# Regrouped softmax chunks at the end of a history pass, and identity products of other lengths, in a six-stage attention kernel

**Profile.** How to read it: one execution, slowest core, us unless ns; L and a number is a source line. 1 busy time by engine, 2 the same in 40 slices (tenths; PEclk the granted TensorE clock), 3 DMA queues, 4 the chain that set the end, 5 groups by cost and what they waited for, 6 DMA issues and landing times. The chain is left out here.

```text
span 895.9 us, 21679 instructions
## 1 busy us (share of the span) xinstructions
PE 843.2 (94%) x8828; PEld 683.6 (76%) x8828; DVE 631.3 (70%) x1289; ACT 549.8 (61%) x952; POOL 104.1 (12%) x116
## 2 busy tenths in 40 slices
PE   3999999999999999987989989999999999999988
PEld 3988888888888888856786963677777777778776
DVE  2655657777777777689963449999999999992253
ACT  1777778688697787783821110367777767778521
POOL 1232222222222222210000000000000000000000
PEclk9999999999999999998979999999999999999988
DMA  3476576567657756618608969969888798715100
GB/s 130 142 201 201 160 219 158 175 173 220 183 177 191 197 167 178 178 37 183 267 1 118 164 128 159 212 134 205 189 182 217 162 198 212 149 75 189 51 1 7
DMA packets 93004, 140.85 MB, mean 157 GB/s; under 512 B 8036, under 2 KB 83302, under 8 KB 92072
## 3 DMA queue, kind: packets, MB, share of 16 engines
q1 hardware_dynamic: 92904, 139.45, 61.5%
HBM read 87.07 MB, written 52.36 MB: 156 GB/s over the span
## 5 line engine op out<-in xcount | busy, mean ns | idle before, releaser
L1416 ACT ACTIVATE prob<-bank 128x1024 f32<-128x1024 f32 (+1 forms) x200 | 191.0, 1005 | 73.8 <-PE bank L1012 73.0
L1908 DVE TENSOR_REDUCE unit_max<-bank 128x1 f32<-128x512 f32 (+1 forms) x350 | 221.3, 676 | 18.4 <-PE bank L988 16.6
L648 PE MATMUL bank<-hc_high,w_high 128*128 128x256 f32 x392 | 115.9, 296 | 8.6 <-POOL hc_low L1476 8.4
L1573 DVE SCALAR_TENSOR_TENSOR normed<-bank,b_centered,rstd_wide 128x256 f32<-128x256 f32 x196 | 85.5, 478 | 48.2 <-ACT rstd_wide L1241 48.2
L1012 PEld LDWEIGHTS bank<-q_stack,k_stack 64*128 64x128 f32 x1568 | 102.6, 187 | 12.5 <-issue 3.8
L648 PE MATMUL bank<-hc_high,w_low 128*128 128x256 f32 x392 | 111.3, 284 | 0.0
L648 PE MATMUL bank<-hc_low,w_high 128*128 128x256 f32 x392 | 111.0, 283 | 0.0
L1012 PE MATMUL bank<-q_stack,k_stack 64*128 64x128 f32 x1568 | 103.0, 268 | 3.7 <-issue 1.5
L1027 PE MATMUL bank<-prob,vals 128*32 128x128 f32 x3136 | 106.4, 276 | 0.0
L988 PE MATMUL bank<-k_stack,q_max 64*128 64x512 f32 (+1 forms) x400 | 98.8, 489 | 2.8 <-DVE unit_max L1908 2.7
L1234 ACT ACTIVATE square<-bank,b_centered 128x256 f32<-128x256 f32 x196 | 81.6, 473 | 26.4 <-PE bank L648 26.4
(11 more groups left out here) (326 smaller groups left out, 1329.9 us busy)
## 6 DMA issues: line engine op xcount, KB each, us to landing
k_stack<-k_scratch SPq DMA_DIRECT2D x112, 336.0 KB, 6.5
k_scratch<-k_high SPq DMA_DIRECT2D x98, 256.0 KB, 3.6
vals<-v_scratch SPq DMA_DIRECT2D x8, 1666.0 KB, 9.5
v_scratch<-vst SPq DMA_DIRECT2D x12, 1088.0 KB, 9.7
hc_raw<-in_ctx_t SPq DMA_DIRECT2D x49, 256.0 KB, 3.1
k_scratch<-k_low SPq DMA_DIRECT2D x49, 256.0 KB, 3.5
w_ffn<-in_l SPq DMA_DIRECT2D x4, 1920.0 KB, 14.6
w_l<-in_l SPq DMA_DIRECT2D x6, 603.0 KB, 5.7
```

Of the source, the lines that this page charges most:

```text
L648: last = nc.tensor.matmul(out_ap, lhs, rhs, start=(n == 0), stop=(n == len(pairs) - 1))
L1416: A(prob[:, e % NPB, :, 0:width], bank[:, at:at + 2, 0:width], ACT.Exp).then_inc(c_exp, 1)
L1573: V.scalar_tensor_tensor(out=normed[:, n // 2 % 2, c, at:at + CH], in0=bank[:, 2 * b + half, (c % 2) * CH:(c % 2 + 1) * CH], scalar=b_cent ...
L1908: V.tensor_reduce(unit_max[:, s % 2, u, hh:hh + 1], bank[:, at[hh], 0:width], AX_X, ALU.max, negate=True).then_inc(c_red, 1)
```

**Old kernel.**

| what | value |
|---|---|
| median of 3 runs | 900.52 us (898.42 to 900.85) |
| the profiled execution: time, span | 897.66 us, 895.9 us |
| busy: TensorE, VectorE, ScalarE, GpSimd | 94%, 70%, 61%, 12% of the span |
| TensorE, VectorE, ScalarE busy, 240 to 300 us (chunk loop) | 60.00, 42.43, 47.49 of 60 us |
| VectorE busy, 396 to 404 and 404 to 416 us (behind the loop) | 7.93 of 8, 11.69 of 12 us |
| TensorE and VectorE busy, 535 to 566 us (first maxima) | 29.83 and 28.19 of 31 us |
| granted clock 862-866, 866-868, 868-876, 876-878, 878-880 us | 1.00, 0.85, 0.50, 0.59, 1.00 |
| ScalarE's first table load | at 12.79 us, 1.28 us long |

**Computes.**

```python
# stage 1: a softmax over a history of 12,544 rows
eh = gelu(layernorm(history @ hist_W + hist_b) * g + b)          # 12544 x 512
aw = softmax(gelu(eh @ ctx_W1 + b1) @ ctx_W2 + b2, axis=rows)    # 12544 x 1
cc = sum(eh * aw, axis=rows)                                     # 512
...
# stage 4: attention of 128 tokens to the same 12,544 rows, 16 heads
kp = vp = history @ Wq.T + bq
x = x + softmax(q @ kp.T / 4) @ vp @ Wo.T + bo
...
# stage 5: retention over the 128 tokens
scores = (q @ k.T) * decay
y = scores @ v                                                    # 16 heads of 16
x = x + gelu(ff) @ w_ff + (silu(x @ w_gated) * groupnorm(y)) @ w_proj
# stage 6: a low-rank feed-forward layer
```

**Patch.**

1. The identity products between the first maxima (`stay_awake_wide`) are 256 columns long where they were 384; those in the first step of stage 4's pipeline stay at 384.
2. ScalarE begins with an activation that loads the GELU table.
3. In retention, 7 identity products are put ahead of the scores and 5 behind them.
4. Chunks 32 to 39 form two groups of four where they formed one of eight. ScalarE takes the exponentials of groups behind chunks 15, 23, 31, 39, 43 and 47 (before: 15, 23, 31, 39, 47). VectorE forms two pieces per chunk of group 3 in chunks 40 to 43, then the first five of the two new groups.
5. Behind the loop, the last chunk's keys and values and the exponential of group (40, 44) come earlier in the order of each engine.

```diff
-GROUPS = [(8 * g, 8 * g + 8) for g in range(5)] + [(40, 44), (44, 48), (48, 49)]
+GROUPS = [(8 * g, 8 * g + 8) for g in range(4)] + [(4 * g, 4 * g + 4) for g in range(8, 12)] + [(48, 49)]
-STEADY = 5
+STEADY = 6
+VISITS = {15: 0, 23: 1, 31: 2, 39: 3, 43: 4, 47: 5}
...
             mean_square(NCH - 1)
             weight_hidden(NP - 3, 0)
             spread_rstd(NCH - 1)
+            values_turn(NCH - 1)
             weight_hidden(NP - 3, 1)
...
-            values_turn(NCH - 1)
             weight_hidden(NP - 1, 0)
...
-            def stay_awake_wide(at):
+            def stay_awake_wide(at, n):
-                nc.tensor.matmul(bank[:, at, 0:3 * P], ident, const[:, 0:3 * P], start=True, stop=True)
+                nc.tensor.matmul(bank[:, at, 0:n * P], ident, const[:, 0:n * P], start=True, stop=True)
...
                 if m > 0:
-                    stay_awake_wide(6)
+                    stay_awake_wide(6, 2)
                 maximum(m)
...
                     if exps[0] == 0:
-                        stay_awake_wide(SUM_BANK)
+                        stay_awake_wide(SUM_BANK, 3)
...
+            stay_awake(7, 7)
             act_s.wait(pe, "kT5")
...
             pe_s.done(last, "scores5")
+            stay_awake(5, 4)
...
+            A(table_now[:, :], ones[:, :], ACT.Gelu)
             high_part(0)
             high_part(1)
...
-                if n + 1 < NCH and (one_past or two_past):
+                if one_past or two_past:
                     keys_full(n)
...
             feature_pair(NCH + 1)
+            values_copy(NCH - 1)
             hide_act(NP - 3)
+            weights(STEADY)
             feature_pair(NCH + 2)
             feature_pair(NCH + 3)
-            keys_full(NCH - 1)
             hide_act(NP - 2)
-            values_copy(NCH - 1)
-            weights(STEADY)
             hide_act(NP - 1)
             weights(STEADY + 1)
...
+            def sums_in(n):
+                group, piece = divmod(n - 2 * GC, GC)
+                if group < 3:
+                    return [(group, piece)] if group >= 0 else []
+                if n < 5 * GC + 4:
+                    return [(3, 2 * piece), (3, 2 * piece + 1)]
+                return [(4, piece - 4)] if n < 6 * GC else [(5, 0)]
...
             variance(NCH - 1)
-            weighted_sum(left[0][0], *left[0][1])
+            weighted_sum(STEADY - 1, *left[0])
             normalise(NCH - 1, 0)
             normalise(NCH - 1, 1)
+            keys_parts(NCH - 1)
             logit(NP - 4)
-            for group, p in left[1:5]:
-                weighted_sum(group, *p)
+            for p in left[1:]:
+                weighted_sum(STEADY - 1, *p)
             logit(NP - 3)
-            for group, p in left[5:]:
-                weighted_sum(group, *p)
+            for p in pieces_of(STEADY):
+                weighted_sum(STEADY, *p)
             logit(NP - 2)
-            keys_parts(NCH - 1)
-            for p in pieces_of(STEADY)[0:2]:
-                weighted_sum(STEADY, *p)
             logit(NP - 1)
-            for p in pieces_of(STEADY)[2:]:
-                weighted_sum(STEADY, *p)
```

More of the change, by code:

```diff
@@ L1267, in values_copy @@
                   bank[:, 7, :].rearrange("p (t h d) -> p t h d", t=2, h=H), ACT.Copy).then_inc(c_vc, 1)
+            A(table_now[:, :], ones[:, :], ACT.Gelu)
             high_part(0)
             high_part(1)
-            def group_before(n):
-                group = (n - GC - 7) // GC
-                return group if (n - GC - 7) % GC == 0 and 0 <= group < STEADY else None
             def feature_pair(n):
@@ L1284, in _ @@
                     hide_act((n - 7) // 2)
-                one_past, two_past = (group_before(n - past) is not None for past in (1, 2))
-                if 1 <= n and group_before(n - 2) is None and group_before(n - 3) is None:
+                one_past, two_past = (VISITS.get(n - past) is not None for past in (1, 2))
+                if 1 <= n and VISITS.get(n - 2) is None and VISITS.get(n - 3) is None:
                     keys_full(n - 1)
@@ L1305, in _ @@
                     feature_pair(n - 1)
-                if n + 1 < NCH and (one_past or two_past):
+                if one_past or two_past:
                     keys_full(n)
-                if group_before(n) is not None:
-                    weights(group_before(n))
+                if VISITS.get(n) is not None:
+                    weights(VISITS.get(n))
                 else:
@@ L1583, in logit @@
                     dve.wait_ge(h_ws, pieces_before((i // GP - 1) * GC))
-                    dve.wait_ge(h_gm, i // GP - 1)
+                    dve.wait_ge(h_gm, sum(hi <= (i // GP - 1) * GC for lo, hi in GROUPS))
                 V.tensor_scalar(logits[:, gb, at:at + width], bank[:, 6, 0:width], v_hist["b2"], None, ALU.add,
@@ L1623, in _ @@
                     logit((n - 8) // 2)
-                group, piece = divmod(n - 2 * GC, GC)
-                if 0 <= group:
+                sums = sums_in(n)
+                if sums:
                     dve.wait_ge(h_rs, n)
+                for group, piece in sums:
                     weighted_sum(group, *pieces_of(group)[piece])
@@ L1638, in _ @@
                     spread_x("xn1")
-            left = [(STEADY - 1, p) for p in pieces_of(STEADY - 1)[NCH - 2 * GC - GC * (STEADY - 1):]]
+            left = pieces_of(STEADY - 1)[1:]
             variance(NCH - 1)
-            weighted_sum(left[0][0], *left[0][1])
+            weighted_sum(STEADY - 1, *left[0])
             normalise(NCH - 1, 0)
             normalise(NCH - 1, 1)
+            keys_parts(NCH - 1)
             logit(NP - 4)
-            for group, p in left[1:5]:
-                weighted_sum(group, *p)
+            for p in left[1:]:
+                weighted_sum(STEADY - 1, *p)
             logit(NP - 3)
-            for group, p in left[5:]:
-                weighted_sum(group, *p)
+            for p in pieces_of(STEADY):
+                weighted_sum(STEADY, *p)
             logit(NP - 2)
-            keys_parts(NCH - 1)
-            for p in pieces_of(STEADY)[0:2]:
-                weighted_sum(STEADY, *p)
             logit(NP - 1)
-            for p in pieces_of(STEADY)[2:]:
-                weighted_sum(STEADY, *p)
             gs = group_stats
```

**Predicted.** VectorE or TensorE's clock was taken to set the path in three places; 2.8 (history pass) + 1.7 (first maxima) + 2.7 (retention), about 7 us, gave 900.5 to 893.5 us, range 889.5 to 898.0.

**Effect.** Change in run time: -1.2%.

| | before | changed |
|---|---|---|
| median | 900.72 us (898.42 to 903.25, 5 runs) | 888.16 us (886.27 to 897.42, 5 runs) |
| ratio, 95% interval | | 0.9881 [0.9846, 0.9916] |
| the same kernel once more, on another occasion | 898.91 us (17 runs) | 891.35 us (887.10 to 895.45, 6 runs) |
| ratio of those, 95% interval | | 0.9905 [0.9881, 0.9928] |
| the profiled execution: time, span | 897.66 us, 895.9 us | 897.42 us, 895.6 us |

By the medians the change is faster by 12.6 us on the first occasion and by 7.6 us on the second; the recorded ratios, which are not the quotients of the medians, give 10.7 and 8.5 us. The first median lies 1.3 us under the forecast range, the second inside it. The profiled execution of the changed kernel is its slowest; the other four took 886 to 890 us. Its trace therefore shows both what the change saves and what can be lost again.

What follows compares the result with a forecast made beforehand.

Steps and rivals of the forecast that it cites:

- End of the history pass: Behind the chunk loop: four of seven sums leave VectorE's queue, about 4.6 us, less 1.3 and 0.5; net 2.8 us.
- Early table load: At ScalarE's start: the early GELU load replaces the one at 12.79 us; under 0.3 us either way.
- First maxima: Stage 4's first maxima: TensorE's step falls to about 0.99 us, VectorE takes over at 1.19; 24 steps give 1.7 us.
- Retention: Around retention's scores: at full clock the transposition could come 4 us earlier; counted 2.7 us, as the clock may fall.
- The way to be slower: Chunks 40 to 47: doubled sums and table visit delay TensorE 1.5 us in each of four; 904.5 us, slower 0.03.

**Why the prediction was right in kind and too small.**

**Main cause.** The change takes separate waits out of the path, and the largest gain in the profiles is TensorE's full clock in retention: the weightings (scores times values) there take 3.64 instead of 7.01 us, and the stretch from the last copy of the attention's result to the layer norm of stage 6 takes 34.6 instead of 38.7 to 40.4 us. Alone, the identity products around retention's scores gave a ratio of 0.9961 [0.9932, 0.9990], about 3.5 us; the regrouped history pass 0.9966 [0.9937, 0.9995], about 3.1 us; both together with the early table load 0.9920 [0.9890, 0.9950], 7.2 us. By these times alone the first two can't be told apart. The short identity products between the first maxima shorten that stretch by 3.2 us (37.7 to 34.5), but what of it reaches the time is not resolved: the whole change took 890.4 us (median of 11 runs) and with the long products put back 891.7 us (8 runs). Measured were 10.7 and 8.5 us on two occasions (by the ratios, 0.9881 and 0.9905), against a forecast of 7 (900.5 to 893.5 us, range 889.5 to 898.0). The direction was right, and the first median, 888.16 us, lies just under the range. That the sum came near is partly luck: retention and the table load were put too low, the history pass a little too high, and the first maxima were also put too low but did not bring their whole gain into the time.

**End of the history pass: forecast 2.8 us, found 2.4.** The reading was that VectorE's queue of 1.14 us sums sets the end and loses four sums, 4.6 us, with 1.8 us given back. From the last mean square of the chunks to the copy that ends the pass the kernel before needed 29.25 us and the regrouped one 26.83. So 2.2 us of the 4.6 were given back where 1.8 were forecast. VectorE has new waits for logits and for an exponential (with only the short products taken back 1.03, 0.20, 0.67 and 0.47 us, where the kernel before had one of 0.50 us for logits), and there are small gaps between them. The 0.5 us forecast for the extra table visit in the loop did not appear: from its first mean square to its last the loop takes 362.85 us with and without the regrouping. In the changed kernel's first profile the clock was 0.79 from 396 to 404 us and the same stretch took 28.2 us; in its second profile, at full clock, 26.8. In the old order the clock was at half for 6.8 us in one profile and 10.2 us in three, and the stretch took 29.2 to 29.3 us in all four. So now that VectorE has no backlog, TensorE's clock seems to count here, where it did not before.

**Early table load: forecast under 0.3 us, found 1.3 to 1.5.** This term was put at almost nothing. The prediction looked only at the first load, at 12.79 us, which the early one replaces. It overlooked that a load for GELU followed at 39.83 us, while the loop was still filling, and held ScalarE's keys back so that TensorE waited 1.29 us. With the early load this wait is gone and the loop takes 361.3 to 361.4 us in three profiles instead of 362.8 in five. Of the other parts only the regrouping touches the loop, and alone it left the loop at 362.85 us. The load was never run alone, so its effect on the whole time was not measured. The Trainium skill, "ScalarE: Activation LUTs", section "What ACT_TABLE_LOAD costs", puts a switch of tables at a load of 1283 ns and a drain of 1380 ns. The traces here agree on the load, 1.28 us. No drain shows around it: in the kernel before an activation ends at 39.82 us, the load runs from 39.83 to 41.11, and the next activation starts at 41.13.

**First maxima: forecast 1.7 us, found 3.2 in the stretch and no sure gain in the time.** That TensorE's step of 1.27 us set the pace, and that VectorE would take over, was right; TensorE's new step was 1.06 us where 0.99 was forecast. The mis-sized term is VectorE's own pace: 1.13 us was found where 1.19 was forecast, because the 1.22 us that one reduction is busy overlap with its neighbour's when nothing is waited for. What the forecast missed is the end of the stretch. TensorE gets ahead of VectorE there and then has nothing to do for 1.40 us, and behind that pause the clock can fall. With the short products alone the kernel took 902.9 us against 899.7, and in its profile the granted clock was 0.50 from 566 to 568 us, 3 us behind the pause. With six more identity products in the pause it took 895.6 against 898.9, and the clock stayed at 1.00 in the profile. The fall does not always follow: both profiles of the changed kernel have the same pause, and the clock stayed at 1.00 for 12 us or more behind it. What comes there is a second stop, of 1.45 and 1.74 us, in the middle of a group of score products that waits for nothing. After the stop the clock was 0.50 up to 594 us in one profile and the pipeline took 288.3 us; in the other it recovered within 6 us and the pipeline took 282.9. Without this stop it took 278.5 to 281.5.

The stop fits a wait of TensorE for its own instructions. All eight profiles have one transfer of the instruction queue at this point, 1.09 to 1.12 us long. In the six profiles without the stop it landed 1.4 to 4.5 us before the fourth group of 16 score products, the one with the stop, began; in the two with the stop it landed 0.9 and 1.4 us after the group had begun, and TensorE went on 1.3 to 1.5 us after the landing. DMA moved 383 and 331 GB/s around the stops (means over 572 to 576 us), but the transfer itself was no longer than elsewhere. Why it came late there, and whether the short products are the reason, was not tried.

**Retention: forecast 2.7 us, found 4.0 to 5.8 when the clock holds.** The mechanism was right: before, TensorE paused 1.2 and 0.9 us around the scores and the clock stood at 0.50 from 868 to 876 us; with the pauses filled and the clock at 1.00 the weightings take 3.64 instead of 7.01 us and the next products 1.97 instead of 3.42. The forecast worked out 4 us and then cut it to 2.7, for fear that products of 16 columns would let the clock fall anyway. In three of four profiles with the new products it did not, and the stretch is 34.6 us each time. In the fourth it fell, with no idle time of TensorE in front of the weightings, and the stretch is 39.4; what let it fall there is open. Without the products it is 38.7 to 40.4 us in four profiles, with 10.2 to 13.6 us at half clock, so the kernel before was profiled in one of its better cases. So the mis-sized step is the cut from 4 to 2.7 us; in the time the products alone gained 3.5 us.

The Trainium skill, "TensorE: Matmul & The Clock Gate", section "What's actually happening", says that the array's clock has a full and a half rate, set by how busy the array has been recently. The traces here agree on the two rates: stretches stand at 1.00 or 0.50 (2.4 or 1.2 GHz), and values between them (0.85 from 866 to 868 us) stand next to stretches of both. That recent activity sets the rate fits the falls behind the pauses around the scores; the fall in retention with these pauses filled, in one profile of four, shows that TensorE without idle time was not enough there.

**The way to be slower.** The doubled sums and the additional table visit in chunks 40 to 47 were feared to hold TensorE up by 1.5 us in each of four chunks. They did not: the loop is not a tenth of a microsecond longer with the regrouping alone.

**What one profile can hide.** The two first profiles differ by only 0.3 us, and from them the change would seem worth nothing. Their parts say otherwise: 2.5, 3.2 and 4.0 us gained at the history pass, the first maxima and retention, 9.2 us lost in the pipeline and 0.6 us in stages 1 to 3, which leaves 0.1 us longer up to the last layer norm; behind it 0.4 us are gained. Stages 1 to 3, whose program is the same in all eight profiles, take 110.9 to 111.2 us in four of them, where TensorE's clock is at half for 6.8 us, and 113.2 to 114.7 us in the other four, with 10.2 to 17.1 us at half clock. The kernel before and the changed one are both among the slower four, so this is a scatter that a comparison of two traces can't see. The parts by their ratios (retention 3.5 us, history pass 3.1) and by the loop (table load about 1.4), with the 1.3 us of the short products that are not clear of noise, make 9.3 us, between the 10.7 and 8.5 us that the whole change measured.

**What to carry to other kernels.**

When a filler product is shortened so that another engine sets the pace, look at the end of the stretch too: the engine that now runs ahead gets a pause there, and the filler taken out between steps may be needed behind the last one. Where identity products keep TensorE's clock up, fill the pauses around small products as well; 24 instructions of about 0.12 us shortened the stretch by 4 us here, in three profiles of four. A function table that an engine needs in the pipeline's first rounds is best loaded before them: about 1.4 us here. Before a sum of parts is judged by one profile, compare the lengths and the granted clock of unchanged stages between profiles: their scatter (up to 3.8 us here) is what one trace can hide.

**What was not expected of the hardware.**

- A pause of 1.40 us behind 27 us in which TensorE was busy nearly throughout was followed by half clock for some 3.4 us between 564 and 570 us in one profile; behind the same pause in the two profiles of the changed kernel the clock held for 12 us or more, and with 12 more instructions in the pause it stayed at 1.00.
- TensorE stopped for 1.45 and 1.74 us at the same instruction, the fourteenth of 16 products, in both profiles of the changed kernel, without a wait in the program, while DMA moved 383 and 331 GB/s (means over 572 to 576 us). The eight profiles have 23 more stops of this kind, of 0.30 to 1.12 us. Each of the 25 ends 1.2 to 1.9 us after a transfer of the instruction queue has landed.
- TensorE's clock was at half for 6.8 us in stages 1 to 3 in four profiles and for 10.2 to 17.1 us in four others, with the same program there.
- VectorE's reductions of 1,024 columns from PSUM are busy 1.22 us each and yet follow each other every 1.13 us when none waits.
